# A transformer layer with mixture of experts on 8 cores: attention loop, layer-norm statistics and expert steps changed

## What was changed

In attention, the program order is rearranged: in iteration i come product and addition of pair i-4, QK^T of pair i, the copy of pair i-3, exp of pair i, mask of pair i-1, PV of pair i-2, and reciprocal and broadcast of pair i-3. For the six inner query blocks (of eight), the first and the sixth key chunk meet only 128 of the 256 query columns in QK^T and PV, and one masking instruction on four 128x128 triangles takes the place of two on 512 columns each. In the layer norms the square moves from VectorE to ScalarE, which reads the float32 source, the staging tiles go from two to four, and square root and reciprocal become Ln and Exp on ScalarE. In the experts, the four broadcasts of the combine weights are issued before their copies, and the wait for the fourth tile after each step becomes a wait per token tile ahead of its first gate matmul (for Silu) and of its first up matmul (for the products). The activation tables are loaded explicitly.

```diff
+        self.STB = sb("stb_s", [128, 4, 512], BF16, OFF_STB)
+        self.STB2 = sb("stb2_s", [128, 4, 512], BF16, OFF_STB2)
...
+        def chunk_cols(gg, b):
+            if not NARROW or gg in (0, NG - 1):
+                return 0, 256
+            if b == 0:
+                return 0, 128
+            if b == 5:
+                return 128, 256
+            return 0, 256
...
-                mm = te.matmul(PS[:, 3 * par + b // 2, 256 * (b % 2):256 * (b % 2) + 256],
+                c0, c1 = chunk_cols(gg, b)
+                mm = te.matmul(PS[:, 3 * par + b // 2, 256 * (b % 2) + c0:256 * (b % 2) + c1],
                                SRCB[r0:r0 + 64, dc, 128 * kc:128 * kc + 128],
-                               SRCB[r0:r0 + 64, dc, 256 + 256 * gg:512 + 256 * gg],
+                               SRCB[r0:r0 + 64, dc, 256 + 256 * gg + c0:256 + 256 * gg + c1],
                                start=(b % 2 == 0), stop=(b % 2 == 1))
...
+            elif NARROW:
+                tri = bass.AP(ESB.tensor, ESB.offset + par3 * 1536,
+                              [[4608, 128], [1024, 2], [384, 2], [1, 128]])
+                tm = self.TMASK.rearrange("p (a c) x -> p a c x", a=2)
+                mm = ve.tensor_mul(tri, tri, tm)
...
-            for b in range(6):
+            bs = range(6) if (not NARROW or gg in (0, NG - 1)) else (1, 0, 2, 3, 4, 5)
+            for bi, b in enumerate(bs):
                 kc = 2 * gg + b
-                mm = te.matmul(PS[0:65, 6 + par, 0:256],
+                c0, c1 = chunk_cols(gg, b)
+                mm = te.matmul(PS[0:65, 6 + par, c0:c1],
                                VTOK[:, kc, h, :],
-                               ESB[:, par3, 256 * b:256 * b + 256],
-                               start=(b == 0), stop=(b == 5))
+                               ESB[:, par3, 256 * b + c0:256 * b + c1],
+                               start=(bi == 0), stop=(bi == 5))
...
-        for gg in range(NG):
-            kcs = list(range(6)) if gg == 0 else [2 * gg + 4, 2 * gg + 5]
-            i0 = gg * H
-            if i0 >= 2:
-                te.wait_ge(sS.h, s_exp[i0 - 1])
-            build_vhat(kcs)
-            for h in range(H):
-                i = i0 + h
+        for i in range(NI + 4):
+            j4 = i - 4
+            if 0 <= j4 < NI:
+                emit_mult(j4)
+                if j4 % 2 == 1:
+                    emit_shift(j4)
+                emit_add(j4)
+            if i < NI:
+                if i % H == 0:
+                    gg = i // H
+                    kcs = list(range(6)) if gg == 0 else [2 * gg + 4, 2 * gg + 5]
+                    if i >= 2:
+                        te.wait_ge(sS.h, s_exp[i - 1])
+                    build_vhat(kcs)
                 emit_qk(i)
-                if i >= 2:
-                    emit_pv(i - 2)
-                if i >= 3 and (i - 3) % 2 == 1:
-                    emit_shift(i - 3)
-                    emit_add(i - 3)
+            if 0 <= i - 3 < NI:
+                emit_copy(i - 3)
+            if i < NI:
                 emit_exp(i)
-                emit_mask(i)
-                if i >= 2:
-                    emit_copy(i - 2)
-                    emit_recip(i - 2)
-                    emit_bcast(i - 2)
-                    emit_mult(i - 2)
-                    if (i - 2) % 2 == 0:
-                        emit_add(i - 2)
-        emit_shift(NI - 3)
-        emit_add(NI - 3)
-        for i in (NI - 2, NI - 1):
-            emit_pv(i)
-            emit_copy(i)
-            emit_recip(i)
-            emit_bcast(i)
-            emit_mult(i)
-            if i % 2 == 0:
-                emit_add(i)
-            else:
-                emit_shift(i)
-                emit_add(i)
+            if 0 <= i - 1 < NI:
+                emit_mask(i - 1)
+            if 0 <= i - 2 < NI:
+                emit_pv(i - 2)
+            if 0 <= i - 3 < NI:
+                emit_recip(i - 3)
+                emit_bcast(i - 3)
 
     def ln_stats(self, plane):
         nc = self.nc
-        te, ve = nc.tensor, nc.vector
-        sT, sV = self.sT, self.sV
-        last_mm = [0, 0]
+        te, ve, se = nc.tensor, nc.vector, nc.scalar
+        sT, sV, sS = self.sT, self.sV, self.sS
+        last_mm = [0, 0, 0, 0]
         for dc in range(DC):
             for tt in range(NTT):
-                k = (dc * NTT + tt) % 2
+                k = (dc * NTT + tt) % 4
+                tile = plane[:, dc, TT * tt:TT * (tt + 1)]
                 ve.wait_ge(sT.h, last_mm[k])
-                sV.inc(ve.tensor_copy(self.STB[:, k, :], plane[:, dc, TT * tt:TT * (tt + 1)]))
-                ve.wait_ge(sV.h, sV.n)
-                sV.inc(ve.tensor_mul(self.STB2[:, k, :], self.STB[:, k, :], self.STB[:, k, :]))
+                se.wait_ge(sT.h, last_mm[k])
+                sV.inc(ve.tensor_copy(self.STB[:, k, :], tile))
+                sS.inc(se.activation(self.STB2[:, k, :], tile, AF.Square))
                 te.wait_ge(sV.h, sV.n)
+                te.wait_ge(sS.h, sS.n)
                 te.matmul(self.PS[0:1, tt, :], self.ONES, self.STB[:, k, :],
                           start=(dc == 0), stop=(dc == DC - 1))
                 sT.inc(te.matmul(self.PS[0:1, 4 + tt, :], self.ONES, self.STB2[:, k, :],
@@ -530,15 +573,14 @@
         ve.wait_ge(sV.h, sV.n)
         sV.inc(ve.scalar_tensor_tensor(rowA, ssv, 1.0 / D, rowB, ALU.mult, ALU.subtract))
         se.wait_ge(sV.h, sV.n)
-        sS.inc(se.activation(rowB, rowA, AF.Sqrt, bias=self.EPS1))
-        ve.wait_ge(sS.h, sS.n)
-        sV.inc(ve.reciprocal(rowA, rowB))
-        ve.wait_ge(sV.h, sV.n)
-        return sV.n
-
+        sS.inc(se.activation(rowB, rowA, AF.Ln, bias=self.EPS1))
+        se.wait_ge(sS.h, sS.n)
+        sS.inc(se.activation(rowA, rowB, AF.Exp, scale=-0.5))
+        return sS.n
...
+            t_cb = [0] * NTT
             for tt in range(NTT):
                 sT.inc(te.matmul(PS[:, tt, :], self.SEL8[:, 128 * e:128 * (e + 1)],
                                  self.CSB[0:8, TT * tt:TT * (tt + 1)],
                                  start=True, stop=True))
-                ve.wait_ge(sT.h, sT.n)
+                t_cb[tt] = sT.n
+            for tt in range(NTT):
+                ve.wait_ge(sT.h, t_cb[tt])
...
-            s_sg = [0, 0]
+            s_sg4 = getattr(self, "_moe_ssg4", [0] * NTT)
             for jj in range(DC):
                 mm = None
                 for dc in range(DC):
                     for tt in range(NTT):
+                        if dc == 0:
+                            te.wait_ge(sS.h, s_sg4[tt])
                         mm = te.matmul(PS[:, tt, :], self.W1EB[:, dc, 128 * jj:128 * (jj + 1)],
                                        self.X1BF[:, dc, TT * tt:TT * (tt + 1)],
                                        start=(dc == 0), stop=(dc == DC - 1))
@@ -835,6 +880,8 @@
                 mm = None
                 for dc in range(DC):
                     for tt in range(NTT):
+                        if dc == 0:
+                            te.wait_ge(sV.h, v_a[tt])
                         mm = te.matmul(PS[:, 4 + tt, :],
                                        self.W1EB[:, dc, 1024 + 128 * jj:1024 + 128 * (jj + 1)],
                                        self.X1BF[:, dc, TT * tt:TT * (tt + 1)],
@@ -846,8 +893,8 @@
                     se.wait_ge(sT.h, t_g)
                     se.wait_ge(sV.h, v_a[tt - 2] if tt >= 2 else v_a[tt + 2])
                     sS.inc(se.activation(self.SGB[:, kb, :], PS[:, tt, :], AF.Silu))
-                    s_sg[kb] = sS.n
-                    ve.wait_ge(sS.h, s_sg[kb])
+                    s_sg4[tt] = sS.n
+                    ve.wait_ge(sS.h, s_sg4[tt])
                     ve.wait_ge(sT.h, t_u)
                     sV.inc(ve.tensor_mul(self.ABF[:, jj, TT * tt:TT * (tt + 1)],
                                          self.SGB[:, kb, :], PS[:, 4 + tt, :]))
@@ -856,12 +903,14 @@
                                          self.ABF[:, jj, TT * tt:TT * (tt + 1)],
                                          self.CBC[:, TT * tt:TT * (tt + 1)]))
                     v_a[tt] = sV.n
-                te.wait_ge(sV.h, v_a[NTT - 1])
+            self._moe_ssg4 = s_sg4
...
+            te.wait_ge(sS.h, max(s_sg4))
+            te.wait_ge(sV.h, max(v_a))
```

More of the change, by code:

```diff
@@ L29 @@
 LN_EPS = 1e-5
+NARROW = True
 SBUF_BYTES = 229376 - 64
@@ L47 @@
 OFF_W1QA = SBUF_BYTES - 16384
+OFF_STB = SBUF_BASE + 180224
+OFF_STB2 = OFF_STB + 4096
+OFF_LNR = OFF_STB2 + 4096
 OFF_ROWA = PHASE
@@ L105 @@
 _vecslot("co", 4)
+_vecslot("cn1", 4)
+_vecslot("cnh", 4)
 assert _vo <= PHASE, _vo
@@ L144, in __init__ @@
         self.d_sel8 = dram("sel8", [8, 1024], dt=BF16)
+        self.d_tmask = dram("tmask", [4, 128, 128], dt=BF16)
         self.d_out = dram("outT", [D, T], kind="ExternalOutput")
@@ L172, in __init__ @@
         self.SEL8 = sb("sel8_s", [8, 1024], BF16, OFF_SEL)
+        self.TMASK = sb("tmask_s", [128, 4, 128], BF16, OFF_LNR + 3072)
         self.CBC = sb("cb", [128, T], BF16, OFF_CB)
```

(99 more changed lines are left out.)

## The computation

```python
# layer: x -> LN( x + LN(x1 + FF(x1)) ),  x1 = LN(src + attn(src))
qkv = src.reshape(B, S, 16, 64)                    # q = k = v, no scale
valid = (abs(k_pos - q_pos) <= 256) & in_range
p = softmax(where(valid, q @ k.T, -1e9)); attn = p @ v
ff = relu(x1 @ W1 + b1) @ W2 + b2                  # 1024 -> 4096 -> 1024
# then mixture of experts, 8 experts, top 2, evaluated densely
combine = top-2 softmax weights of x @ Wg.T + bg
for e in range(8):
    gate, up = split(x @ w1[e].T, 2)
    acc += combine[:, e] * ((silu(gate) * up) @ w2[e].T)
out = LN(x + acc)
```

## Where the time went without the edit

| | before |
|---|---|
| time, median of 3 runs (lowest, highest) | 4202.03 us (3951.13, 4244.97) |
| the profiled execution: time, span of its slowest core | 3973.83 us, 3972.7 us |
| TensorE matmul busy | 2592.3 us (65%) |
| VectorE busy | 1379.5 us (35%) |
| ScalarE busy | 524.5 us (13%) |
| granted TensorE clock, mean of each core | 0.885 to 0.901 |
| attention, 110 to 965 us | 855 us: TensorE busy 434.24, VectorE 435.27, ScalarE 222.60 |

### Profiler output for the unedited kernel

The page is one execution under the profiler, slowest core; times in us unless marked ns, Lnnn a source line. Parts: engine busy times, 40 slices in busy tenths (PEclk is TensorE's granted clock), DMA queues, the critical chain, the costliest instruction groups (busy, mean ns, idle before and its releaser), DMA issues. The chain is left out here.

```text
span 3972.7 us, 28535 instructions; the slowest of 8 cores (3927.7 to 3972.7 us)
## 1 busy us (share of the span) xinstructions
PE 2592.3 (65%) x10399; PEld 1133.4 (29%) x10564; DVE 1379.5 (35%) x2130; ACT 524.5 (13%) x706; POOL 95.6 (2%) x113
## 2 busy tenths in 40 slices
PE   0455555544279999332377778777877878788782
PEld 0222222222034444100133333333333333333330
DVE  0545545455611111776213122132222222222237
ACT  0222222222121111102010100101000010100100
POOL 0000000000000000000000000000000000000000
PEclk9999999999689999666699889999999999878776
DMA  7000000000103321200304021040302204021012
GB/s 170 1 0 0 0 0 0 0 0 10 17 3 40 43 22 17 85 0 0 48 0 64 1 48 16 0 64 0 59 6 43 21 0 64 1 50 14 1 16 85
DMA packets 120905, 100.53 MB, mean 25 GB/s; under 512 B 102328, under 2 KB 104376, under 8 KB 117696
## 3 DMA queue, kind: packets, MB, share of 16 engines
q0 software_dynamic: 113360, 72.36, 13.2%
q1 hardware_dynamic: 7408, 26.33, 1.9%
HBM read 162.65 MB, written 8.39 MB: 43 GB/s over the span
## 5 line engine op out<-in xcount | busy, mean ns | idle before, releaser
L830 PE MATMUL ps<-x1bf,w1e 128*128 128x512 bf16 x2005 | 565.2, 448 | 336.4 <-DVE abf L855 274.7
L873 PE MATMUL ps<-abf,w2e 128*128 128x512 bf16 x2007 | 488.5, 407 | 88.1 <-DMA w2e<-mw 44.2
L852 DVE TENSOR_TENSOR abf<-sgb,ps 128x512 bf16<-128x512 bf16 x256 | 174.8, 683 | 1068.5 <-PE ps L838 1067.9
L838 PE MATMUL ps<-x1bf,w1e 128*128 128x512 bf16 x2008 | 462.9, 387 | 2.3
L830 PEld LDWEIGHTS ps<-x1bf,w1e 128*128 128x128 bf16 x2048 | 224.0, 112 | 678.1 <-issue 531.8
L848 ACT ACTIVATE sgb<-ps 128x512 bf16<-128x512 f32 x256 | 145.9, 596 | 1725.8 <-PE ps L830 1224.7
L432 PE MATMUL ps<-rden,onesr_s 1*64 1x256 bf16 x128 | 49.6, 387 | 412.6 <-DVE rden L426 412.6
L873 PEld LDWEIGHTS ps<-abf,w2e 128*128 128x128 bf16 x2048 | 210.2, 103 | 366.4 <-issue 195.0
L886 DVE TENSOR_TENSOR y<-y,ps 128x512 f32<-128x512 f32 x256 | 158.8, 682 | 401.2 <-PE ps L873 401.2
L377 ACT ACTIVATE esb<-ps,negm_s 128x1536 bf16<-128x1536 f32 x128 | 197.0, 1540 | 736.6 <-PE ps L365 736.6
L838 PEld LDWEIGHTS ps<-x1bf,w1e 128*128 128x128 bf16 x2048 | 202.9, 99 | 251.6 <-issue 40.9
(11 more groups left out here) (117 smaller groups left out, 1595.8 us busy)
## 6 DMA issues: line engine op xcount, KB each, us to landing
w1e<-mw POOLq DMA_DIRECT2D x8, 4096.0 KB, 25.6
w2e<-mw POOLq DMA_DIRECT2D x64, 256.0 KB, 4.1
y<-srcT SPq DMA_DIRECT2D x1, 8192.0 KB, 56.6
w2s<-w POOLq DMA_DIRECT2D x32, 256.0 KB, 4.1
src<-srcT SPq DMA_DIRECT2D x1, 8192.0 KB, 26.0
outT<-ostg SPq DMA_DIRECT2D x8, 1024.0 KB, 3.9
srcb<-srcT POOLq DMA_DIRECT2D x1, 5120.0 KB, 61.7
w1qa<-w POOLq DMA_DIRECT2D x2, 2048.0 KB, 46.8
```

What stands on the lines that cost most here:

```text
L830: mm = te.matmul(PS[:, tt, :], self.W1EB[:, dc, 128 * jj:128 * (jj + 1)], self.X1BF[:, dc, TT * tt:TT * (tt + 1)], start=(dc == 0), stop=( ...
L838: mm = te.matmul(PS[:, 4 + tt, :], self.W1EB[:, dc, 1024 + 128 * jj:1024 + 128 * (jj + 1)], self.X1BF[:, dc, TT * tt:TT * (tt + 1)], start ...
L852: sV.inc(ve.tensor_mul(self.ABF[:, jj, TT * tt:TT * (tt + 1)], self.SGB[:, kb, :], PS[:, 4 + tt, :]))
L873: mm = te.matmul(PS[:, bk + tt, :], self.W2E[:, m % 2, dffc, :], self.ABF[:, dffc, TT * tt:TT * (tt + 1)], start=(dffc == 0), stop=(dffc = ...
```

## Measured

The kernel now needs 15.5% less time.

| | before | after |
|---|---|---|
| median of 10 runs (lowest, highest) | 4057.79 us (3951.13, 4244.97) | 3359.12 us (3348.86, 3749.98) |
| ratio, 95% interval | | 0.8446 (0.8408 to 0.8483) |
| a core read stage by stage (core 4) | 3927.7 us, clock 0.901 | 3343.5 us, clock 0.909 |

The kernel became 15.5% faster. In some executions of either kernel one die or both run at a lower clock and take some 150 to 390 us more; the ratio leaves these out, and so, in the profile after, only cores 4 to 7 are read.

What follows compares the result with a forecast made beforehand. The prediction took attention to be bound by TensorE and VectorE taking turns, neither full. Savings of 320 us there, 130 in the experts, 44 and 35 in layer norms, together about 530 of 3970, gave 3440 us, range 3330 to 3640.

Steps and rivals of the forecast that it cites:

- What bounds attention: Attention: TensorE and VectorE take turns; the 1.74 us reciprocal's broadcast waits 412.6 us, with next QK^T, exp and mask behind it.
- The size in attention: Attention: a pair goes from 6.7 us, building of V included, to 4.2 us; times 128 about 320 us removed.
- The stall in the experts: Experts, 56 steps: with waits per tile, 2.5 us of each 4.9 us stall stays, so 130 us go.
- The clock in the experts: Experts: a clock staying up through the shorter stall may add some tens of us; denser matmuls may take as much again.
- The layer norms: Four layer norms: Exp of about 2 us replaces a 12.9 us reciprocal, squares go to ScalarE; 44 and 35 us saved.
- The rival: Denser stages: clock falls to 0.75, adding 390 us, and attention keeps 6.7 us a pair; about 4150 us; slower: chance 0.02.

## Looking back

### Why the prediction was right

The main cause of the gain is the order of the instructions in attention. With the old order put back alone (narrow chunks and single mask kept) the kernel took 3605.7 us, 266 us more than the changed one, and the stage 822 us in place of 572, while TensorE was busy for 406 and 410 us and VectorE for 419 and 411. Of these 266 us the stage accounts for 250. The experts' shorter stalls come second, worth 215 us when the old wait is put back alone, and the layer norms third, 89 us by their stretches of the trace (no run changed them alone). The runs with one edit were made on another chip, where the changed kernel's time is known to about 15 us.

*What bounds attention.* The prediction said that TensorE and VectorE took turns around a reciprocal of 1.74 us, because the next QK^T, exp and mask stood behind its broadcast. That held, with one thing left out: in every second iteration mask and reciprocal stood behind PV, the shift matmul and its addition. In the changed kernel TensorE waits 93 us for reciprocals in place of 413, and VectorE, with a pair every 4.0 us, sets the pace.

*The size in attention.* The forecast was 4.2 us a pair, from 6.7, and 320 us saved; it was 572 / 128 = 4.5 us with the building of V, from 882 / 128 = 6.9, and 310 us. That the saving came out so close is in part luck: both times were put 0.2 to 0.3 us too low, the old one because the stretch read, 110 to 965 us, cuts off the ends of the stage. The steady loop of the inner blocks takes 4.0 us a pair; three round trips of 0.64 us in two pairs, 0.96 us a pair where 1.2 had been estimated, are all that VectorE idles in it. Not in that loop are the three masks that stay in each of the 32 pairs of the two outer blocks (34.8 us of VectorE) and VectorE's wait of 27.6 us for the transposes of V. The narrower matmuls hardly count once the order is changed: with full width and two masks the stage took 605 us, 33 more, and VectorE's busy time grew by just that. In the old order, where each piece of work stands in the chain, narrowing was worth 60 us.

*The stall in the experts.* The forecast was that 2.5 us of 4.9 would stay at each of the 56 boundaries between two steps of an expert, 130 us gone. In the trace 1.73 + 0.75 = 2.48 us stayed, and the idle time before the gate matmuls fell from 274 to 140 us. The reason held too: the third and fourth token tile wait for a Silu that stands behind a product of VectorE.

*The clock in the experts: the term that was mis-sized.* The prediction put some tens of microseconds on a clock that stays up and let denser matmuls take them back, so that its sum has nothing for the clock. The first did happen and the second is not seen: the up matmuls took 379 ns in the mean before and after. After 4.9 us of idle time the first gate matmuls ran at half clock (1.2 GHz, weight loads 0.43 us apart where full clock has 0.21), and 32 of them took 8.72 us. So it was at all of the 56 boundaries; after idle times of 1.7 and 0.8 us that stayed so in 11 of 56 on core 4, and in the other 45 none was slow. The mean of the gate matmuls fell from 440 to 396 ns. At seven matmuls of 0.213 us each (half of the pace of 0.43 us after the wait), 1.5 us a boundary, the 45 make 67 us saved on core 4. With the 134 us of stall, and 8 us more of waits for the DMA of the second weights, `w2e` (61.1 against 53.3), that is the 193 us by which the stage became shorter. The clock of the whole stage rose from 0.91 to 0.94 there, and on core 6, the slowest before, from 0.88 to 0.94. The runs show the cause: with the full wait back the kernel took 3555.4 us, and with the same wait filled by 18 useless matmuls 3464.0 us, 91 us less. The time came out 81 us under the 3440 us that were forecast. Core 4 became 584 us shorter, 54 more than the 530 forecast, and the clock's 67 are the largest part of that. The other 27 lie in the starting point: the forecast subtracts from 3970 us, the slowest core of one execution, 42 us above core 4, where the median after the change is 16 us above core 4. The Trainium skill, in TensorE: Matmul & The Clock Gate, section "HAM oscillation — how this bites in real kernels", describes a matmul kernel in which the wait for data after each short burst of matmuls puts the clock back, so that every burst begins slow. The trace of the kernel before agrees, though its waits are for VectorE: 8.72 us for the 32 gate matmuls after the wait against 7.07 us for the 32 up matmuls that follow.

*The layer norms.* Forecast were 44 us for the reciprocals and 35 for the squares, 79 together; measured were 89. The wait for the row fell from 22.4 to 11.4 us, 11 in each of four as forecast. The squares gave more, since the 614 ns passes of ScalarE overlap: in the last layer norm 32 of them are busy for 17.0 us, 0.53 us a tile, where a tile on VectorE took 2 times 0.43 us and some idle time, 0.90 us together. The Trainium skill, in VectorE: DVE Perf Modes, section "First, the fixed hardware budget", says that a reciprocal is an iterated division in the pipe; the trace agrees in kind, with 12.9 us for a row of 2048 elements whose product with itself took 2.3 us.

*The rival.* It had the kernel at 4150 us, by a clock of 0.75 under denser work and an attention that kept its 6.7 us a pair. Neither came: the clock of the experts' stage went up, and a pair takes 4.5 us. Only the feed-forward of core 4 shows something of the kind, 477 us at 0.97 against 468 at 0.99. On cores 5 to 7 of the same execution its second matmuls, those with `w2`, took 381, 381 and 379 ns in the mean, on core 4 384; before the change the four cores had 379 to 386. That looks like scatter between cores and not like the change.

### What to carry to other kernels

When two engines are each busy half of a loop and none is full, look for the one instruction that one waits for and the other's next work stands behind; here moving whole stages of other iterations in front of it was worth more than making its neighbours smaller, 250 to 277 us against 33 to 60. Once a loop is bound by one engine, count a saving only if it takes work off that engine. A stall of TensorE costs its length and what it does to the clock after it: here a wait cut from 4.9 to 2.5 us saved 2.4 us each time by its length, and in 45 of 56 times 1.5 us more by the clock. Count such cases over all repetitions of a loop; a single boundary from the trace would have said that the shorter waits always keep the clock up.

### What the runs showed of the hardware

A TensorE that had idled for 4.9 us in the experts' loop ran about the next seven matmuls at half clock, costing about 1.5 us more, in 56 of 56 cases on every core. After 2.5 us in two pieces it did so in 11 to 14 of 56 (cores 4 to 7 of the changed kernel), after 1.1 us in none (all cores of the kernel with useless matmuls in the wait). Matmuls whose results nobody reads, put into a wait of 4.9 us, made the kernel 91 us faster (3464.0 against 3555.4 us). ScalarE's passes of 614 ns over 128x512 elements followed each other every 0.53 us, so their mean duration overstates the pace. A round trip from VectorE to one matmul of 256 columns and back left VectorE idle for 0.64 us.
